# First attention of a three-layer program: 66-row score matmuls, transposes issued last, and VectorE's product copy ahead of its row maximum

## The edit

The far bias gets two sets of 9 rows instead of one, so an operand has 66 rows. In `q` the upper set holds values only for the first 64 queries of a tile, the lower set only for the last 64, and the rest is zero. The new operand `kx` holds, for the 64 keys in the middle of the diagonal block, the `km` rows in one set and the `kp` rows in the other, so that block is one 64-column matmul on all 128 query rows instead of two on 64 each. All matmuls of scores of a step are issued first, then all transposes. `band_tiles` uses all 66 rows, against zeros in `tb`. The loads behind `band_ops` go from 3 a head to 7, and those behind `base_ops` from 4 to 6; GpSimd clears `q` and `tb` once before the first load. VectorE copies the product with V (`keep_out`) between the window's addition and the row maximum instead of behind the maximum.

```diff
@@ -183,7 +183,7 @@
 K_PARTS = (0, 1, 2, 0, 1, 0)
 STACK = len(Q_PARTS) * HD
 FARROWS = 9
-KROWS = STACK + FARROWS
+KROWS = STACK + 2 * FARROWS
 
 
 def stacked(dst, parts, order):
@@ -503,7 +503,8 @@
         q_s = st.sb("q", [KROWS, 2, SEQ], BF16)
         kp_s = st.sb("kp", [KROWS, 2, SEQ], BF16)
         km_s = st.sb("km", [KROWS, 2, SEQ], BF16)
-        tb_s = st.sb("tb", [STACK, 2, 2 * (P + 1)], BF16)
+        kx_s = st.sb("kx", [KROWS, 2, QT, 64], BF16)
+        tb_s = st.sb("tb", [KROWS, 2, 2 * (P + 1)], BF16)
         band = st.sb("band", [P, 2, QT, P])
         raw = st.sb("raw", [P, 2, 2, 2, P + 1])
         far = st.sb("far", [P, 2, 2, P])
@@ -526,6 +527,7 @@
         ctxp = shared[:, 1, BW:BW + QT * HD].rearrange("p (t e) -> p t e", t=QT)
         mask_loaded = st.sem("mask_loaded")
         band_ops, base_ops = ([st.sem(f"{n}_ops{i}") for i in range(2)] for n in ("band", "base"))
+        ops_clear = st.sem("ops_clear")
         win_stored = st.sem("win_stored")
         win_loaded = [[st.sem(f"win_loaded{i}_{half}") for half in range(2)] for i in range(2)]
         band_mm, band_raw, far_masked, band_kept = (st.sem(n) for n in ("band_mm", "band_raw", "far_masked", "band_kept"))
@@ -552,10 +554,19 @@
             @block.sync
             def _(sp):
                 def load_head(g, par):
-                    for dst, src in ((q_s[0:STACK, par, :], qh[g]), (kp_s[0:STACK, par, :], kh[g]), (tb_s[:, par, :], tab[g])):
+
+                    upper, lower = slice(STACK, STACK + FARROWS), slice(STACK + FARROWS, KROWS)
+                    halves = lambda a: a.rearrange("r (t h c) -> r t h c", t=QT, h=2)
+                    q_far, q_rows = halves(qf[g]), q_s[:, par, :]
+                    for dst, src in ((q_s[0:STACK, par, :], qh[g]), (kp_s[0:STACK, par, :], kh[g]), (tb_s[0:STACK, par, :], tab[g]),
+                                     (halves(q_rows[upper])[:, :, 0, :], q_far[:, :, 0, :]),
+                                     (halves(q_rows[lower])[:, :, 1, :], q_far[:, :, 1, :]),
+                                     (kp_s[upper, par, :], kf[0, g]), (kp_s[lower, par, :], kf[0, g])):
                         sp.dma_start(dst, src).then_inc(band_ops[par], 16)
-                    for dst, src in ((q_s[STACK:KROWS, par, :], qf[g]), (kp_s[STACK:KROWS, par, :], kf[0, g]), (km_s[0:STACK, par, :], kh[g]),
-                                     (km_s[STACK:KROWS, par, :], kf[1, g])):
+                    for dst, src in ((km_s[0:STACK, par, :], kh[g]), (km_s[upper, par, :], kf[1, g]), (km_s[lower, par, :], kf[1, g]),
+                                     (kx_s[0:STACK, par], halves(kh[g])[:, :, 0, :]),
+                                     (kx_s[upper, par], halves(kf[1, g])[:, :, 0, :]),
+                                     (kx_s[lower, par], halves(kf[0, g])[:, :, 0, :])):
                         sp.dma_start(dst, src).then_inc(base_ops[par], 16)
 
                 def window_trip(g, par):
@@ -583,6 +594,7 @@
                 sp.dma_start(masks[:, 0, :], cst["mask_c"]).then_inc(mask_loaded, 16)
                 sp.dma_start(masks[:, 1, :], cst["mask_p"]).then_inc(mask_loaded, 16)
                 sp.dma_start(gather[:], cst["gather8"]).then_inc(mask_loaded, 16)
+                sp.wait_ge(ops_clear, 2)
                 load_head(0, 0)
                 window_trip(0, 0)
                 passes(sp, run)
@@ -593,9 +605,9 @@
 
                     for k in range(2):
                         ts = slice((2 * pair + k) * P, (2 * pair + k + 1) * P)
-                        pe.matmul(shared[:, k, 0:P + 1], q_s[0:STACK, par, ts], tb_s[:, par, 0:P + 1], start=True,
+                        pe.matmul(shared[:, k, 0:P + 1], q_s[:, par, ts], tb_s[:, par, 0:P + 1], start=True,
                                   stop=True)
-                        mm = pe.matmul(shared[:, k, P + 1:BW], kp_s[0:STACK, par, ts], tb_s[:, par, P + 1:BW],
+                        mm = pe.matmul(shared[:, k, P + 1:BW], kp_s[:, par, ts], tb_s[:, par, P + 1:BW],
                                        start=True, stop=True)
                     mm.then_inc(band_mm, 1)
 
@@ -603,29 +615,22 @@
 
                     par, t = s // QT, s % QT
                     lo = t * P
+                    cuts = ((0, lo, kp_s[:, par, :]), (lo, lo + 64, None), (lo + 64, SEQ, km_s[:, par, :]))
+                    turns = [kt for kt in (t - 1, t, t + 1) if 0 <= kt < QT]
                     for bank in range(2):
                         b0, b1 = bank * 512, (bank + 1) * 512
-                        todo = []
-                        if max(lo + 64, b0) < b1:
-                            a = max(lo + 64, b0)
-                            todo.append((slice(0, P), a, b1, q_s[:, par, lo:lo + P], km_s[:, par, a:b1]))
-                        if b0 < min(lo, b1):
-                            a = min(lo, b1)
-                            todo.append((slice(0, P), b0, a, q_s[:, par, lo:lo + P], kp_s[:, par, b0:a]))
-                        if b0 <= lo < b1:
-                            todo.append((slice(0, 64), lo, lo + 64, q_s[:, par, lo:lo + 64], km_s[:, par, lo:lo + 64]))
-                            todo.append((slice(64, P), lo, lo + 64, q_s[:, par, lo + 64:lo + P],
-                                         kp_s[:, par, lo:lo + 64]))
-
-                        turns = [kt for kt in (t - 1, t, t + 1) if 0 <= kt < QT and b0 <= kt * P < b1]
-                        for j, (rows, c0, c1, lhs, rhs) in enumerate(todo):
-                            mm = pe.matmul(scores[rows, s % 2, bank, c0 - b0:c1 - b0], lhs, rhs, start=j == 0,
-                                           stop=j == len(todo) - 1 and not turns, skip_group_check=True)
-                        for kt in turns:
-
-                            mm = pe.matmul(scores[:, s % 2, bank, kt * P - b0:kt * P + P - b0],
-                                           pwin[:, par, kt, (t - kt + 1) * P:(t - kt + 2) * P], ident[:], start=False,
-                                           stop=kt == turns[-1], is_transpose=True, skip_group_check=True)
+                        todo = [(max(c0, b0), min(c1, b1), k) for c0, c1, k in cuts if max(c0, b0) < min(c1, b1)]
+                        closed = not any(b0 <= kt * P < b1 for kt in turns)
+                        for j, (c0, c1, k) in enumerate(todo):
+                            rhs = kx_s[:, par, t, :] if k is None else k[:, c0:c1]
+                            mm = pe.matmul(scores[:, s % 2, bank, c0 - b0:c1 - b0], q_s[:, par, lo:lo + P], rhs, start=j == 0,
+                                           stop=closed and j == len(todo) - 1, skip_group_check=True)
+                    for j, kt in enumerate(turns):
+                        bank, at = kt * P // 512, kt * P % 512
+                        last = j == len(turns) - 1 or turns[j + 1] * P // 512 != bank
+                        mm = pe.matmul(scores[:, s % 2, bank, at:at + P],
+                                       pwin[:, par, kt, (t - kt + 1) * P:(t - kt + 2) * P], ident[:], start=False,
+                                       stop=last, is_transpose=True, skip_group_check=True)
                     mm.then_inc(base_done, 1)
 
                 def turn(n, s):
@@ -662,7 +667,7 @@
                         n, par, t = NSTEP * i + s, s // QT, s % QT
                         more = not (last and par == 1)
                         if t == 0:
-                            pe.wait_ge(base_ops[par], 64 * (i + 1))
+                            pe.wait_ge(base_ops[par], 96 * (i + 1))
                         if t in (0, PAIRS - 1):
                             pe.wait_ge(win_loaded[par][t // (PAIRS - 1)], 64 * (i + 1))
                         if not (first and s < 2):
@@ -678,7 +683,7 @@
                             turn(n - 1, s - 1)
                         if more and t < PAIRS:
                             if t == 0:
-                                pe.wait_ge(band_ops[1 - par], 48 * (i + 1 + par))
+                                pe.wait_ge(band_ops[1 - par], 112 * (i + 1 + par))
                             if not (first and s < 2):
                                 pe.wait_ge(out_kept, n - 1)
                             if t == 2:
@@ -687,7 +692,7 @@
 
                 pe.wait_ge(mask_loaded, 48)
                 pe.wait_ge(corners, 6)
-                pe.wait_ge(band_ops[0], 48)
+                pe.wait_ge(band_ops[0], 112)
                 for pair in range(PAIRS):
                     since(pe, band_raw, pair)
                     band_tiles(pair, 0)
@@ -735,10 +740,10 @@
                         row = scores[:, s % 2, :, :].rearrange("p b c -> p (b c)")
                         dve.tensor_tensor(row[:, lo:hi], row[:, lo:hi], cwin[:, par, t, off:off + hi - lo],
                                           ALU.add).then_inc(window_added, 1)
+                        if not (first and s < 2):
+                            keep_out(n - 2, s)
                         dve.wait_ge(window_added, n + 1)
```

(4 more changed lines are left out.)

## The program it belongs to

```python
q = split_heads(hidden_states @ Wq + bq)
k = split_heads(hidden_states @ Wk + bk)
v = split_heads(hidden_states @ Wv + bv)
...
scores = jnp.einsum('bhqd,bhkd->bhqk', q, k) / scale
...
c2p = jnp.take_along_axis(c2p_att, ..., axis=-1)   # q times a position row, chosen by the distance
...
p2c = jnp.take_along_axis(p2c_att, ..., axis=-1)   # k times a position row, chosen by the distance
p2c = jnp.swapaxes(p2c, -1, -2)
scores = scores + (c2p + p2c) / scale
probs = jax.nn.softmax(scores, axis=-1)
```

## Where the time went without the edit

| | before |
|---|---|
| median of 3 runs | 3339.26 us (3327.37 to 3370.0) |
| profiled execution, its own time | 3328.67 us |
| profiled execution, span | 3326.9 us |
| busy PE / PE weight load / DVE | 2613.7 / 1565.6 / 2124.3 us |
| busy ACT / POOL | 1490.7 / 1019.5 us |
| score step's row maximum (L739) | 256, 1225 ns each, from 94.4 us |
| first and last start of `base` (L622, L626) | 91.9 and 985.4 us |
| steps in the stretch 500 to 900 us | 120 |
| mean granted clock of TensorE over the span | 0.869 |
| granted clock, first 12 of 40 slices (83 us each), tenths | 7 5 9 8 9 9 9 9 9 9 9 8 |

### One profiled run, no edit

The page is one execution under the profiler, slowest core; times in us unless marked ns, Lnnn a source line. Parts: engine busy times, 40 slices in busy tenths (PEclk is TensorE's granted clock), DMA queues, the critical chain, the costliest instruction groups (busy, mean ns, idle before and its releaser), DMA issues. The chain is left out here.

```text
span 3326.9 us, 63636 instructions
## 1 busy us (share of the span) xinstructions
PE 2613.7 (79%) x22422; PEld 1565.6 (47%) x22422; DVE 2124.3 (64%) x3639; ACT 1490.7 (45%) x2334; POOL 1019.5 (31%) x1347
## 2 busy tenths in 40 slices
PE   3799999999985778775857967964888888876667
PEld 1466666666663564553324734732333333334545
DVE  4476777777777756755978638646666555545454
ACT  2355555555553444433215425421444444443443
POOL 2233333333324414311967017011222222221111
PEclk7598999999997889887988978976888777778898
DMA  7344444444421101100002002014111111100000
GB/s 184 92 111 102 102 114 114 109 115 113 109 71 48 32 15 40 27 14 3 0 29 50 6 24 50 7 40 153 40 38 39 38 38 40 42 12 12 8 12 20
DMA packets 222883, 184.23 MB, mean 55 GB/s; under 512 B 39748, under 2 KB 191896, under 8 KB 220696
## 3 DMA queue, kind: packets, MB, share of 16 engines
q1 hardware_dynamic: 222744, 182.35, 21.5%
HBM read 103.02 MB, written 60.25 MB: 49 GB/s over the span
## 5 line engine op out<-in xcount | busy, mean ns | idle before, releaser
L2238 ACT ACTIVATE dh_probT<-dh_tt 128x1024 f32<-128x1024 f32 x288 | 291.8, 1028 | 370.7 <-PE dh_tt L2010 370.7
L739 DVE TENSOR_REDUCE ah_negmax<-ah_scores 128x1 f32<-128x1024 f32 x256 | 313.5, 1225 | 8.9
L762 ACT ACTIVATE ah_probT<-ah_turned 128x512 f32<-128x512 f32 x256 | 152.9, 597 | 358.5 <-PE ah_turned L636 358.5
L808 POOL TENSOR_TENSOR ah_far<-ah_masks,ah_raw 128x512 f32<-128x512 f32 x128 | 134.3, 1049 | 577.7 <-ACT ah_raw L768 577.3
L2171 DVE TENSOR_REDUCE dh_tile_max<-dh_sa 128x8 f32<-128x1024 f32 x192 | 234.7, 1222 | 108.4 <-PE dh_sa L1975 108.0
L636 PE MATMUL ah_turned<-ident_s,ah_prob 128*128 128x128 f32 x2048 | 287.0, 285 | 1.4 <-ACT ah_prob L783 1.4
L783 ACT ACTIVATE ah_prob<-ah_scores,ah_negmax 128x1024 f32<-128x1024 f32 x256 | 284.0, 1109 | 0.0
L736 DVE TENSOR_TENSOR ah_scores<-ah_scores,ah_cwin 128x256 f32<-128x256 f32 (+1 forms) x256 | 106.6, 416 | 260.4 <-PE ah_scores L622 138.8
L636 PEld LDWEIGHTS ah_turned<-ident_s,ah_prob 128*128 128x128 f32 x2048 | 246.0, 153 | 2.3 <-issue 2.2
L2039 PE MATMUL dh_outp<-dh_probT,dh_v 128*32 128x512 f32 (+3 forms) x1536 | 232.7, 650 | 2.6 <-ACT dh_outT L2243 2.3
L724 DVE COPY ah_probT<-ah_turned 128x512 f32<-128x512 f32 x256 | 176.8, 691 | 22.8 <-PE ah_turned L636 20.7
(11 more groups left out here) (481 smaller groups left out, 5926.4 us busy)
## 6 DMA issues: line engine op xcount, KB each, us to landing
aa_win<-ah_band SPq DMA_DIRECT2D x128, 256.0 KB, 3.9
ah_pwin<-aa_win SPq DMA_DIRECT2D x128, 192.0 KB, 3.4
ah_cwin<-aa_win SPq DMA_DIRECT2D x128, 192.0 KB, 3.8
ffn0a_v_prev<-ffn0a_v_own SPq DMA_DIRECT2D x14, 520.0 KB, 4.5
ffn1a_v_prev<-ffn1a_v_own SPq DMA_DIRECT2D x14, 520.0 KB, 4.8
dh_q_s<-df_qh SPq DMA_DIRECT2D x64, 96.0 KB
dh_k_s<-df_kh SPq DMA_DIRECT2D x64, 96.0 KB
dh_q_t<-df_qh SPq DMA_DIRECT2D x64, 96.0 KB, 2.4
```

What stands on the lines that cost most here:

```text
L739: dve.tensor_reduce(negmax[:, s % 2:s % 2 + 1], row, AX.X, ALU.max, negate=True).then_inc(max_ready, 1)
L762: act.activation(probT[:, s % 2, 0:QT // 2, :], turned[:, 0:QT // 2, :], ACT.Copy).then_inc(kept_a, 1)
L2238: act.activation(probT[:, j], tt[:, (TS * par + j) % 2], ACT.Exp).then_inc(exp_done, 1)
```

## Expected

The prediction took tied ScalarE and TensorE chains to bound the changed stage's 256 steps, with ScalarE mostly setting the pace. Sum: 3339 + 56 (loads) - 12 (shorter TensorE chain) - 15 (early stage) = 3368 us, range 3315 to 3405.

## On the chip

The kernel now needs 2.3% more time.

The changed kernel takes 3402.36 us (median of 4 runs, 3400.76 to 3409.54) against 3333.32 us for the kernel before in the same set (4 runs, 3317.39 to 3370.0): a ratio of 1.0228, with a 95% interval of 1.0182 to 1.0273. The change makes the program slower. The range of the prediction, 3315 to 3405 us, held by 2.6 us; the loss, 69 us, is more than twice the forecast one, which was 29 us (3368 - 3339).

A forecast was written before the change was run, and what follows sets the result against it.

The forecast's parts named there:

- the loads lie on the path: Head's first step: `band_tiles` waits for seven loads instead of three, and the whole delay reaches the next turn, 56 us.
- the saved TensorE work mostly beside it: Changed stage: one 64-row matmul and idle time go, 22.4 us over 119 steps, mostly off the path.
- The longer way of the loads: Head's first step: band tiles' weights go 1.75 us later, 56 us over 32 heads.
- the issue slots of the kernel before: Load queue at a head boundary: seventh slot at 615.78, so the weights could go at about 618.98.
- TensorE stands still meanwhile: Head's first step: TensorE idles during the longer wait, ScalarE's band copy and exponential come behind; 1.75 us a head.
- the forecast gains of 27 us: Changed stage: some 12 us from TensorE's shorter half of the tie and 15 us early in the stage.
- 12 us a stage from steps at full clock: About two steps a head can use TensorE's shorter chain: 0.3 to 0.4 us a head, some 12 us.
- 15 us from the early part at a low one: Early in the stage, at granted clock near 0.5 to 0.8, TensorE is the slower chain: 15 us gained.
- the later row maximum costs nothing: VectorE's row maximum comes about 0.3 us later, with over half a microsecond to spare before the exponential: no cost.

The follow-up runs named there:

- the kernel with the short wait: Changed kernel with its four far-row loads behind `base_ops` and band tiles on 48 rows: 3365.67 us, 0.9853 of the kernel before; repeated at 3366.26 us, 0.9899.
- the second set: Kernel before and changed kernel rerun unaltered on another chip than the first set: kernel before 3360.02 us, its copy 3349.99 us, changed kernel 3411.26 us, 1.0175.
- the first and third sets: Follow-up sets varying load waits, filling transposes and VectorE order against the kernel before, which took 3415.07 us in the first and 3405.6 us in the third.

## Looking back

### Why the prediction was partly right, and the loss more than twice as large

**The main cause.** The changed kernel is slower because TensorE's band tiles, in each head's first step, now wait for seven loads instead of three. It pays twice: for the longer way from the first load to the tiles, and for the half clock at which TensorE runs for 7.9 us, on the mean, after it has stood still. With the four extra loads moved behind a later wait and all else of the change kept, the kernel took 3366.3 us beside 3426.3 us for the changed one: 60.0 us back. With all seven loads kept in the wait, but TensorE kept busy during it by 30 needless transposes a head, it took 3375.8 us, 50.5 us back, at a granted clock of 0.99 in the stage instead of 0.87. The two gains overlap and were not tried together. Both were measured in a set in which the kernel before took 3405.6 us, so that the change cost 21 us there and not 69 us.

**Where the change acts: right.** The prediction said that the loads lie on the path and the saved TensorE work mostly beside it. Nearly the whole loss is in this stage (79.7 us of 80.9 us between the two traces), and putting the kernel before's own seven loads into the wait made it 27 us slower with nothing else changed.

**The loads' cost: on the path as forecast, but smaller.** The longer way of the loads was put at 1.75 us a head, 56 us. From the first load's issue to the tiles it grew from 4.45 to 5.78 us on the mean of 31 heads, 1.33 us or 41 us in all. The forecast was read from one head whose way was 4.20 us, shorter than the mean. Two other errors went against each other: the last of the seven loads was issued later than the issue slots of the kernel before had it, since the two halves of q's far rows alone held the queue for 1.93 us, and the tiles started 2.08 us after the issue of the pair that holds the last load had begun (624.96 - 622.88), not 3.2 us. TensorE's waits for these loads grew by more, from 37.2 to 98.0 us, since it also reached the wait earlier: 2.6 us after the first load's issue instead of 3.2 us.

**The step that failed: TensorE's stop was priced as idle time alone.** The prediction wrote that TensorE stands still meanwhile and counted the delay, but nothing for what the stop does to TensorE behind it. In the stage the granted clock fell from 0.95 to 0.87. The changed stage has 2 x 0.13 x 971 = 252 us at the low level, the one before 2 x 0.05 x 894 = 89 us, so 163 us more. What one of these microseconds costs can be read in two ways. In a second trace of the kernel before, a head at 1.00 took 27.55 us and one at 0.75 took 32.76 us; a mean of 0.75 is half the time at each level, so some 16.8 us at the low one cost 5.2 us, 0.31 us for each. (In its first trace there is one such head, 37.26 us long instead of 26.9 us with 27.3 us at the low level: 0.38 us for each.) In the changed kernel the 30 needless transposes took the low level from 2 x 0.13 x 993 = 258 us to 2 x 0.01 x 938 = 19 us and gave 50.5 us back, 0.21 us for each. So the 163 us cost 34 to 62 us as an estimate, and the lower end is that of the changed kernel itself. With the 41 us of the loads that makes 75 to 103 us, of which 79.7 us were measured. Up to 23 us would be left for the forecast gains of 27 us, and at the changed kernel's own price nothing. The Trainium skill describes the same thing in "TensorE: Matmul & The Clock Gate", section "HAM oscillation — how this bites in real kernels": a loop that waits for a transfer once in every pass starts each pass at the low clock. The trace of the changed kernel agrees, with 0.66 in the 10 us behind such a wait and 1.00 before it; the kernel before had shorter stops, of 0.3 to 2.0 us from the third head on, and only one of them was followed by a stretch at 0.50.

**The gains: the steps got shorter, the heads did not by as much.** The forecast had 12 us a stage from steps at full clock and 15 us from the early part at a low one. The steps gained more than the 12 us. The 64-row pair's idle time, 22.4 us in 119 steps, is nearly gone. Between ScalarE's copies in steps without band tiles the gain is 0.07 to 0.08 us, since ScalarE's chain sets the pace there: the trace of the kernel before (copies at 605.31 and 608.26) gives 2.95 us, that of the changed one (620.51 and 623.38) 2.87 us. In heads wholly at full clock, a head's last window addition started 21.4 us behind its band tiles in the kernel before (27 heads) and 20.1 us in the kernel with the short wait (22 heads of two traces): 1.3 us a head, where the forecast had 0.3 to 0.4 us. But such a head, from tiles to tiles, took 26.9 us before and 27.5 us there. The two come from different sets, in which the way of the windows through memory took 0.4 us more as well (see what stays open), so no exact price follows; a gain of 1.3 us a head is not there.

The early part did gain: the fourth group of band tiles started 91.3 us behind the first (170.21 - 78.96) instead of 100.5 us (175.99 - 75.51), in a stretch whose mean clock from 90 to 190 us was 0.80 instead of 0.69. That is 9 us of the forecast 15 us. With VectorE's old order put back in the kernel with the short wait, the time moved by 3.5 us (3365.7 and 3369.2 us): the later row maximum costs nothing, as forecast, and the earlier product copy gains next to nothing.

**What the forecast did not see in the rows.** In the kernel before, the next head's loads are not released by the last window addition but by the queue that issues them, which is still issuing window loads. Instructions in order of time, kernel before:

```profile
605.31 0.60 ACT L762 ACTIVATE ah_probT<-ah_turned 128x512 f32<-128x512 f32 x1 [1.41 <-PE ah_turned L636]
...
608.26 0.60 ACT L762 ACTIVATE ah_probT<-ah_turned 128x512 f32<-128x512 f32 x1 [1.26 <-PE ah_turned L636]
...
611.19 1.27 SPq L573 DMA_DIRECT2D ah_cwin<-aa_win  x2
...
612.24 0.37 DVE L736 TENSOR_TENSOR ah_scores<-ah_scores,ah_cwin 128x192 f32<-128x192 f32 x1 [0.33 <-PE ah_scores L626]
...
613.03 0.35 SPq L556 DMA_DIRECT2D ah_q<-aa_qh  x1
```

The addition ends at 612.61 and the window loads' issue at 612.46, and the first load goes at 613.03; the loads were issued 0.8 us after the addition before them on the mean. In 29 of 31 heads they went within 0.60 us of the end of the window loads' issue. So a head is a loop that closes over SyncE: loads, band tiles of four steps, GpSimd's finish, the store, the window loads, the next loads. Whatever is put into it is paid once a head, and time saved on TensorE outside it becomes a longer wait. The heads at full clock show it: with the short wait the last addition came 1.3 us earlier behind the tiles, but the next head's loads went 23.4 us behind them and not earlier than the 22.6 us of the kernel before, and TensorE then stood still for 2.7 us instead of 1.0 us. Over the stage TensorE waited 67.4 us with the short wait and 37.2 us in the kernel before, and the clock was 0.89 and 0.95. How much of this is the quicker score block and how much the slower way through memory in that set, no run of its own shows.

**What stays open.** The kernel before varies between sets (3333 to 3415 us), and the cost of the change with it: 1.0228, 1.0175 and 1.0076. Where the kernel before is slow it already runs at a low clock: in the set with 1.0076 its clock over the span was 0.844 and that of the changed kernel 0.846, while it was 0.858 and 0.848 in the set with 1.0175. The traces point to one thing that differs with the set and not with the kernel, the way of the windows through memory. From the issue of a head's first window stores to the issue of the window loads that wait for them (means of 28 heads), both kernels took 4.2 to 4.3 us in the set of the result and 4.35 us in the second set, and the kernels of the first and third sets, of both kinds, took 4.5 to 4.7 us. This way is in the loop that sets a head's length. That it is what makes the kernel before slower there is argued, not shown: it has no trace from those two sets. The kernel with the short wait took 3366 us on both chips on which it ran, where the kernel before took 3415 and 3406 us. It was not tried on a chip where that takes 3333 us; if it takes 3366 us there too, the rest of the change costs something on that chip.

### What to carry to other kernels

Before putting more loads behind a wait, look at who waits: on TensorE a stop is paid once as idle time and can be paid again at the lower clock of what follows, and in this kernel the two were of about the same size (41 us, and 34 to 62 us as an estimate). A wait of one or two microseconds in a loop is worth a separate semaphore, so that the first consumer waits only for what it reads. And when TensorE work is made shorter, ask what it waits for at the end of the loop, since a chain of transfers outside TensorE turns the saving into a longer stop.

### What the runs showed of the hardware that was not expected

- The granted clock fell to 0.50 behind stops as short as 1.46 us (kernel before, tiles at 311.50) and stayed there for 27.3 us, while other stops of up to 1.95 us left it at 1.00 (the same trace, tiles at 175.99). The length of the stop alone did not decide it in these runs.
- Thirty needless transposes a head, 3.4 us of TensorE work at full clock, made the program 50.5 us faster, with the stage's clock at 0.99 instead of 0.87.
- A microsecond at the low level cost 0.31 and 0.38 us in two heads of the kernel before and 0.21 us over the changed kernel's stage, as estimates from the figures above.
- Two loads of 9.0 KB each, in pieces of 64 bf16 values (72 pieces a load), took the issuing queue 1.93 us, and two loads of 18.0 KB in full rows took it 0.81 us. Neither the bytes nor the number of pieces alone sets this: one load of 48 rows in 384 pieces of the same size (`kx` from `kh`, at 625.03 in the changed kernel) took 0.64 us.
- One and the same program took 3333, 3415, 3360 and 3406 us in four sets, the last three on three chips.
